# A graph network of four layers on one core: one test behind the first round instead of three, with all the code of the usual case in one line behind it

## The chip, the cores and the metric

The kernel runs on one core of one Trainium2 chip. The metric is the device time of one execution in microseconds (us); the median of some executions is compared. PE is TensorE, DVE is VectorE, ACT is ScalarE, POOL is GpSimd, SP is SyncE.

## What is computed

A graph of 3,125 nodes (64 values each) and 103,125 edges goes through four layers, each on the layer norm of what the layer before left, with a residual. Cut to what matters:

```python
h = relu(layernorm(x)); x = x + L0(h, edges)     # similarity of the two ends of each edge, weighted sums
h = relu(layernorm(x)); x = x + L1(h, edges)     # three propagations with w = deg^-1/2[src] * deg^-1/2[dst]
h = relu(layernorm(x)); x = x + L2(h, edges)     # sum over neighbours, then two 64x64 matrices with relu
h = relu(layernorm(x)); x = x + L3(h, edges)     # gate by sigmoid(edge_attr @ W_edge), mean over edges
```

with, for L3, `out = segment_sum(gate * (x @ W_node.T + b_node)[col], row) / max(count, 1)`.

## The kernel before

The edges are turned into dense blocks of 128 x 3200 between nodes, 25 blocks in all: the counts `c` (used by L1 and L2) and the gates `g` (used by L3). The program has three parts, each a block of five programs, one for each engine, that meet at its start: preparation, a part that orders the edges anew if they are unordered (left out here, by a test), and the last part, from 86 us on, which this case is about.

In the last part each engine first calls its `*_builds` function inside `build()`, then does its share of `layers()`. The building works on windows of 64 edges in each group of nodes. If no group has more than 64 edges, one round is enough; with more, further rounds add to what the first one wrote. How many are needed is counted by DVE (`count_rounds`), written to a table in SBUF and read by each engine into a register (`rounds_of`). The first round is written out in straight code, for all 25 blocks; the further ones are loops. With this data one round is enough.

`plan()` (line 735) writes this for every engine: `one(0)`, then `with eng.If(rounds > 1)` (line 762) around `between`, a loop over `one(r)` and `after`. So in the usual case an engine passes over the code of the further rounds. Behind it each `*_builds` does one tiny operation that raises the semaphore `built` (L897 on POOL, L1033 on ACT, L1219 on DVE, a matmul of two columns on PE). `weights` of the layers, and the loads of the count blocks from the fifth pair on, wait for `built` to be 4.

Then `layers()`: DVE adds what the round left in turned-back banks of PSUM to `xs` (`passed`, L1973; each waits for the semaphore `back`, which PE raises bank by bank), takes the mean (L1797, L1798), centres (`y`, L1799), and with ACT's squares and roots makes the operands of the first propagation (L1803 to L1826, ACT's casts L1706). This is the opening. Then comes the function `paths()`:

```python
def paths(eng, rounds, narrow, wide):
    with eng.If(rounds < 2):
        narrow()
    with eng.If(rounds > 1):
        wide()
```

`narrow()` is the usual case: PE multiplies with count blocks that stay in SBUF in bf16 (L1518), three propagations for L1 and one for L2. `wide()` does the same with blocks in f32 that are fetched in loops. Behind `paths` comes the ending, the same for both: the rest of L2, and L3. There SP loads a row block of gates (L1505, 1.6 MB each), DVE transposes it in squares of 32 (L1870, two operations for a row block), PE multiplies (L1518 in `use(b)`, 16 matmuls a row block), and DVE scales and adds (L2032, L2035), from where SP writes out (L1510, L1512). PE's `first(5, 5)` is its first work in the ending; it waits for ACT's `take(5, 5)` (L1724). So an engine meets three tests: L762, the one around `narrow()` (L1438), and the one around `wide()` (L1440).

The functions that the diff touches, with what calls them:

Of the kernel before, what the change touches and what calls it, by code (L numbers as in the profile page):

```python
# [692 lines left out]
def build(nc, k, table, st, st_dram, deg, rec_dram, whT, rn_row, cap, uD, coef, marks, c16_dram, c_dram, g_dram, prime_dram):  # L693
# [3 lines left out]
    with Mem(nc, "b") as l:  # L697
# [41 lines left out]
        def plan(eng, head, first, step, end, between=None, after=None):  # L739
# [22 lines left out]
            with eng.If(rounds > 1):  # L762
                if between:
                    between()
                with eng.Fori(1, rounds) as r:
                    one(r)
                if after:
                    after()
            return rounds
# [5 lines left out]
        def pool_builds(pool):  # L775
# [120 lines left out]
            plan(pool, head, first, step, end, widen)  # L896
# [30 lines left out]
        def act_builds(act):  # L927
# [104 lines left out]
            rounds = plan(act, head, first, step, end, None, close)  # L1032
            nc.scalar.activation(gate_at[:, 3:4], k["ones"][:, 0:1], ACT.Copy).then_inc(s["built"], 1)  # L1033
            return rounds

        def dve_builds(dve):
# [181 lines left out]
            rounds = plan(dve, head, first, step, end, restart, close)  # L1218
            nc.vector.memset(k["t"][:], 0.0).then_inc(s["built"], 1)  # L1219
            return rounds  # L1220

        def pe_builds(pe):
# [140 lines left out]
            rounds = plan(pe, head, first, step, end, restart, again_back)  # L1363
            mm(ps[:, 7, 0:2], k["zeros16"][:, 0:P], k["zeros16"][:, 0:2], True).then_inc(s["built"], 1)
            return rounds
# [28 lines left out]
def layers(nc, k, builds, deg, xs, c16_dram, c_dram, g_dram, out, w1_in, b1_in, w2_in, b2_in, wn_in, bn_in):  # L1394
    v = nc.vector
    with Mem(nc, "layers") as l:
# [119 lines left out]
        def _(pe):  # L1516
# [118 lines left out]
            paths(pe, builds["pe"](pe), narrow, wide)  # L1635
            def use(b):
                pe.wait_ge(s["read"], SECONDS.index(("node", b // 4)) + 1)
                if b == 0:
                    pe.wait_ge(s["took"], 4 * NP2)
                    for i in range(4):  # L1640
                        mm(ps[:, i, SQ * (WIDTH - 1):SQ * WIDTH], k["zeros16"][:], k["zeros16"][:, 0:SQ], True)
                for i in range(4):
                    if i % 2 == 0:
                        pe.wait_ge(s["squared_off"], 2 * b + i // 2 + 1)
                    for a in range(2):
                        n = SQ * (WIDTH - a)
                        ins = mm(ps[F * a:F * a + F, i, 0:n].rearrange("p (h c) -> p h c", c=SQ), y[:, b, :], gt[b % KEEP][:, i, a:NB:2, :],
                                 b == 0)
                    ins.then_inc(s["used"], 1)

            def back(k_):
                for j in range(4 * k_, min(4 * k_ + 4, WIDTH)):
                    m = P if 2 * j + 1 < NB else F
                    ins = nc.tensor.transpose(ps[:, 4 + k_, P * (j - 4 * k_):P * (j - 4 * k_) + m],
                                              across[0:m, j, :, :].rearrange("p s c -> p (s c)"), k["ident"][0:m, 0:m])
                ins.then_inc(s["back_g"], 1)

            first(5, 5)
            turn(6, 6, "z")
            output(5)  # L1660
            first(6, 6)
            turn(7, 0, "h")
            turn(8, 1, "h")
            node(0)
            output(6)
            use(0)
            node(1)
            turn(9, 2, "h")
            use(1)
            use(2)  # L1670
            node(2)
            turn(10, 3, "h")
            use(3)
            use(4)
            node(3)
            use(5)
            use(6)
            for q in range(4, 7):
                turn(7 + q, q, "h")
                use(3 + q)  # L1680
                node(q)
            for b in range(10, NB):
                use(b)
# [3 lines left out]
            for k_ in range(4):  # L1687
                back(k_)
# [421 lines left out]
```

## Time and profile before

| | us |
|---|---|
| median of 3 runs (970.4 to 977.22) | 972.65 |
| the profiled execution | 970.56 |
| its span, from the first to the last instruction | 968.9 |
| building of the blocks begins | 86.7 |
| first product of the layers | 649.3 |
| last operation of VectorE | 965.3 |

All times in the rows below count from the start of the span. "Idle before" tells how long the engine had nothing to do ahead of a group, and what ended it; "issue" there means that nothing in the profile explains it. PEclk is the clock granted to TensorE as a share of 2.4 GHz: 1.00, or 0.50 for 1.2 GHz.

### The profile page before, as it was taken

The numbers are of one execution on the slowest core, as the hardware profiler recorded it, in microseconds if no ns is written. First come the engines' busy times: TensorE is split into PE (matmuls) and PEld (weight loads), VectorE is DVE, ScalarE is ACT, GpSimd is POOL, SyncE is SP. The second block draws the span as 40 slices with busy tenths as digits, with TensorE's granted clock in tenths as the row PEclk, the third lists the DMA queues.
The fourth block names the chain that finished last, engine by engine and source line by source line (L and its number), as shares of the span: only waits on it lengthen the run. The fifth ranks groups of instructions, "written<-read, shape, count | busy, mean of one in ns | idle before, by whom it ended". The sixth has DMA issues, their size and how long they took to land. (4 is left out here: it accounts for less than half of the span.)

```text
span 968.9 us, 33791 instructions
## 1 busy us (share of the span) xinstructions
PE 824.2 (85%) x14318; PEld 585.6 (60%) x14318; DVE 831.3 (86%) x1187; ACT 611.0 (63%) x2095; POOL 202.1 (21%) x376
## 2 busy tenths in 40 slices
PE   1694659988889988998989898859999998998996
PEld 0561535555555554555555555459999998985543
DVE  8884879999999999999998899755765797798996
ACT  0873558788777877888777787629999952011000
POOL 5826812232222322223222232020000000000000
PEclk9797679999999999999999999979999999997998
DMA  8943237567765776757775567899200000985993
GB/s 195 217 130 56 61 72 170 140 173 180 167 169 138 181 173 166 169 147 188 172 177 144 138 171 171 205 370 396 97 2 2 2 1 1 374 307 179 356 423 94
DMA packets 44059, 161.72 MB, mean 167 GB/s; under 512 B 13892, under 2 KB 16534, under 8 KB 40182
## 3 DMA queue, kind: packets, MB, share of 16 engines
q1 hardware_dynamic: 34054, 133.22, 44.8%
q0 software_dynamic: 8192, 25.07, 13.4%
q8 instruction: 118, 1.93, 0.8%
q10 hardware_dynamic: 1648, 1.11, 0.5%
q14 instruction: 47, 0.39, 0.1%
HBM read 76.00 MB, written 63.72 MB: 144 GB/s over the span
## 5 line engine op out<-in xcount | busy, mean ns | idle before, releaser
L1224 PEld LDWEIGHTS b_ps<-b_mv,b_soh 64*128 64x128 bf16 x9600 | 161.2, 95 | 128.5 <-DVE b_mv L1088 66.4
L1224 PE MATMUL b_ps<-b_mv,b_soh 64*128 64x50 bf16 (+1 forms) x9600 | 184.2, 189 | 61.1 <-DVE b_mv L1088 37.3
L1518 PE MATMUL b_ps<-layers_u,layers_c 128*128 128x192 bf16 x2500 | 210.6, 247 | 9.0 <-DVE layers_u L1826 6.6
L1518 PEld LDWEIGHTS b_ps<-layers_u,layers_c 128*128 128x128 bf16 x2500 | 207.6, 98 | 12.0 <-issue 8.8
L957 ACT ACTIVATE b_c_row<-b_ps 128x300 bf16<-128x300 f32 (+1 forms) x275 | 117.0, 425 | 50.9 <-PE b_ps L1224 48.8
L1088 DVE TENSOR_TENSOR b_mv<-b_mv,b_parts 128x2808 bf16<-128x2808 bf16 x100 | 145.9, 1459 | 1.6
L1715 ACT ACTIVATE k_passed<-layers_c 128x128 bf16<-128x128 bf16 x450 | 131.4, 294 | 0.0
L977 ACT ACTIVATE b_pos<-b_ps,k_coef 128x1024 f32<-128x1024 f32 x100 | 92.8, 928 | 60.6 <-PE b_ps L1224 56.0
L1127 DVE TENSOR_TENSOR b_y<-b_sim,b_ps 128x512 f32<-128x512 f32 (+1 forms) x175 | 109.4, 627 | 18.8 <-PE b_ps L1281 11.6
L1083 DVE TENSOR_TENSOR b_soh<-k_numbers,b_bits 128x2304 bf16<-128x2304 bf16 x100 | 122.8, 1228 | 0.0
L1224 PE MATMUL b_ps<-b_unit,b_wh_b 64*128 64x512 f32 (+1 forms) x350 | 97.8, 601 | 10.9 <-ACT b_fld L943 6.5
L1116 DVE SCALAR_TENSOR_TENSOR b_sim<-b_ps,k_coef,b_pos 128x1024 f32<-128x1024 f32 x100 | 104.4, 1044 | 2.9 <-ACT b_pos L977 2.9
L810 POOL COPY b_bits<-b_fld 128x72 bf16<-128x72 bf16 x100 | 40.3, 403 | 273.5 <-DVE b_mv L1088 273.5
L1224 PE MATMUL b_ps<-b_y,b_u_b 128*64 128x512 f32 (+1 forms) x350 | 93.8, 584 | 0.0
L1870 DVE STREAM_TRANSPOSE layers_c<-layers_c 128x1600 f32<-128x1600 f32 x50 | 88.7, 1817 | 2.0 <-DMA layers_c<-g_blocks 1.4
L1715 ACT ACTIVATION_READ_ACCUMULATOR k_passed<-layers_c 128x1 f32 x450 | 84.5, 188 | 0.0
L1518 PE MATMUL b_ps<-layers_c,layers_y 128*64 128x384 f32 (+1 forms) x400 | 73.4, 518 | 0.0
L1224 PEld LDWEIGHTS b_ps<-b_unit,b_wh_b 64*128 64x128 f32 x350 | 30.5, 187 | 59.8 <-DVE b_sim L1116 36.7
L961 ACT ACTIVATE b_g_row<-b_ps 128x300 f32<-128x300 f32 (+1 forms) x156 | 64.0, 423 | 0.0
L957 ACT ACTIVATE b_a_row<-b_ps 128x300 f32<-128x300 f32 (+1 forms) x143 | 61.6, 431 | 0.0
L961 ACT ACTIVATE head_odd<-b_ps 128x300 f32<-128x300 f32 (+1 forms) x144 | 59.3, 424 | 0.0
L1832 DVE TENSOR_REDUCE layers_y<-b_ps 128x128 f32<-128x384 f32 (+1 forms) x52 | 27.9, 537 | 35.1 <-PE b_ps L1518 34.8
(274 smaller groups left out, 1065.3 us busy)
## 6 DMA issues: line engine op xcount, KB each, us to landing
layers_c<-g_blocks SPq DMA_DIRECT2D x25, 1600.0 KB, 9.2
c_blocks<-b_c_row SPq DMA_DIRECT2D x25, 800.0 KB, 3.6
g_blocks<-b_g_row SPq DMA_DIRECT2D x48, 400.0 KB, 5.5
g_blocks<-head_odd SPq DMA_DIRECT2D x48, 400.0 KB, 5.7
layers_c<-c_blocks SPq DMA_DIRECT2D x12, 1600.0 KB, 18.5
k_passed<-b_sent POOLq DMA_DIRECT2D x24, 768.0 KB, 7.0
prep_attr<-in_edge_attr SPq DMA_DIRECT2D x1, 2842.0 KB
prep_attr<-in_edge_attr SPq DMA_DIRECT2D x2, 1400.0 KB
```

Source lines behind the costliest of these rows:

```text
L810: nc.gpsimd.tensor_copy(out, in_).then_inc(s["doubled"], 1)
L957: nc.scalar.activation(out, src[:, :, at, :, :], ACT.Copy).then_inc(s["evac"], 1)
L961: ins = nc.scalar.activation(by_group[:, j, :, :, lo - SQ * j:hi - SQ * j], src[:, :, 2, :, lo - a:hi - a], ACT.Copy, scale=kept[:, 0:1] i ...
L977: nc.scalar.activation(side(pos, g), read(v, g), ACT.Relu, scale=coef[:, 0:1]).then_inc(s["pos"], 1)
L1083: nc.vector.tensor_tensor(halves(soh[b][:, 0:n, :]), nums(P), twice(1, P), ALU.is_equal)
L1088: nc.vector.tensor_tensor(mv[b][:, 0:n, 1:7, :].rearrange("p n q (h two) -> p n q h two", two=2), hi[:, :, None, :, :].to_broadcast(six), ...
L1116: nc.vector.scalar_tensor_tensor(side(sim[g % 2], g), read(v, g), coef[:, 1:2], side(pos, g), ALU.mult, ALU.add).then_inc(s["sgn"], 1)
L1127: nc.vector.tensor_tensor(y[g % 2][:, here], sim[g % 2][:, here], ps[:, AT + i % 2 if closing(v) else AT, 0:n], ALU.mult).then_inc(s["scal ...
L1224: return nc.tensor.matmul(out, lhsT, rhs, start=start, stop=True, skip_group_check=True)
L1518: return nc.tensor.matmul(out_, lhsT, rhs, start=start, stop=True, skip_group_check=True)
L1715: nc.scalar.activation(junk[:, at % 4, :], blocks[:, b, h * P:h * P + P], ACT.Copy, accum_out=counts[:, b, h:h + 1]).then_inc(s["counted"], 1)
L1870: v.transpose(gt[b % KEEP][:, i:i + 2, :, :].rearrange("p s h c -> p (s h c)"), rows[b % RING][:, i * SQ * NB:i * SQ * NB + n]).then_inc(s ...
```

## The change

`plan()` no longer holds the test: it returns the number of rounds and a function `more` that writes the further rounds. The operation that raises `built` becomes a function `done`. On PE, ACT and DVE all that follows the first round is written inside `paths()`: in its first branch `done`, the opening, `narrow()` and the ending; in its second branch `more`, `done`, the opening, `wide()` and the ending once more. `paths()` itself is as it was. POOL keeps its test behind the first round around `more`, and SP's program keeps its order.

```diff
@@ plan
             rounds = one(0)
-            with eng.If(rounds > 1):
+
+            def more():
                 if between:
                     between()
                 with eng.Fori(1, rounds) as r:
                     one(r)
                 if after:
                     after()
-            return rounds
+            return rounds, more
@@ pool_builds
-            plan(pool, head, first, step, end, widen)
+            rounds, more = plan(pool, head, first, step, end, widen)
+            with pool.If(rounds > 1):
+                more()
@@ dve_builds (act_builds and pe_builds likewise)
-            rounds = plan(dve, head, first, step, end, restart, close)
-            nc.vector.memset(k["t"][:], 0.0).then_inc(s["built"], 1)
-            return rounds
+            def done():
+                nc.vector.memset(k["t"][:], 0.0).then_inc(s["built"], 1)
+
+            return *plan(dve, head, first, step, end, restart, close), done
@@ layers, the vector program (scalar likewise; tensor the same without an opening)
-            rounds = builds["dve"](dve)
-            passed(0)
...
-            paths(dve, rounds, narrow, wide)
-            for b in range(EARLY, 7):
-                square_off(b)
...
+            rounds, more, done = builds["dve"](dve)
+
+            def opening():
+                passed(0)
...
+            def ending():
+                for b in range(EARLY, 7):
+                    square_off(b)
...
+            def whole(path, before):
+                c.n = 0
+                before()
+                opening()
+                path()
+                ending()
+
+            paths(dve, rounds, lambda: whole(narrow, done), lambda: whole(wide, lambda: (more(), done())))
```

How this moves instructions. DVE, behind the last product (`b_y`, 128x128) of the first round, before: the test is followed by the code of further rounds (L1207 is in `restart`), which has some 500 rows in this listing:

```order
L1116 SCALAR_TENSOR_TENSOR b_sim<-b_ps,k_coef,b_pos 128x128
L1127 TENSOR_TENSOR b_y<-b_sim,b_ps 128x128
L762 COMPARE_AND_BRANCH
L1207 TENSOR_TENSOR k_passed<-k_passed,b_fld 128x512 x3
L1207 TENSOR_TENSOR k_passed<-k_passed,b_fld 64x128
L1208 TENSOR_SCALAR b_kept<-b_ps 128x1
```

and the same place now (L1223 is the memset of `done`, L1998 the addition in `passed`):

```order
L1120 SCALAR_TENSOR_TENSOR b_sim<-b_ps,k_coef,b_pos 128x128
L1131 TENSOR_TENSOR b_y<-b_sim,b_ps 128x128
L1444 COMPARE_AND_BRANCH
L1223 MEMSET k_before 128x25
L1998 TENSOR_TENSOR k_xs<-k_xs,b_ps 128x512
L1822 TENSOR_REDUCE layers_mean<-k_xs 128x8
```

The further rounds no longer stand between the last product and the layers. PE, behind the last operation of `narrow()` (the turn of `layers_acc`), before: two branches, and then the code of `wide()`:

```order
L1518 MATMUL b_ps<-layers_w,layers_u 128x64 x4
L1554 MATMUL b_ps<-k_ident,layers_acc 128x128 x2
L1438 UNCONDITIONAL_BRANCH
L1440 COMPARE_AND_BRANCH
L1518 MATMUL b_ps<-k_zeros 128x2 x2
L1633 MATMUL b_ps<-k_ident,layers_wn 128x64
```

and now, where the first work of the ending comes next:

```order
L1524 MATMUL b_ps<-layers_w,layers_u 128x64 x4
L1560 MATMUL b_ps<-k_ident,layers_acc 128x128 x2
L1524 MATMUL b_ps<-layers_u,layers_w 64x256 x2
L1560 MATMUL b_ps<-k_ident,layers_acc 64x128
L1524 MATMUL b_ps<-layers_w,layers_u 128x64 x4
```

No branch stands between `narrow()` and the ending any more. DVE's last operations (L2032, L2035 before; L2060, L2063 now), before:

```order
L2035 TENSOR_TENSOR k_xs<-k_xs,layers_acc 128x512
L2032 TENSOR_TENSOR layers_acc<-b_ps,k_before 128x64
L2035 TENSOR_TENSOR k_xs<-k_xs,layers_acc 128x64
L75 UNCONDITIONAL_BRANCH
```

and now, with the second branch behind them (some 660 rows up to its own end):

```order
L2063 TENSOR_TENSOR k_xs<-k_xs,layers_acc 128x512
L2060 TENSOR_TENSOR layers_acc<-b_ps,k_before 128x64
L2063 TENSOR_TENSOR k_xs<-k_xs,layers_acc 128x64
L1444 UNCONDITIONAL_BRANCH
L1446 COMPARE_AND_BRANCH
L1211 TENSOR_TENSOR k_passed<-k_passed,b_fld 128x512 x3
```

The code that an engine passes over now stands behind its last work.

## Rows read from the trace of the kernel before

**Rows 1.** The page: busy time and share of the span of each engine.

```profile
PE 824.2 (85%) x14318; PEld 585.6 (60%) x14318; DVE 831.3 (86%) x1187; ACT 611.0 (63%) x2095; POOL 202.1 (21%) x376
```

**Rows 2.** The chain of waits in order of time: start, length (us), what.

```profile
632.09 3.20 PE b_ps L1224 x16
635.29 0.69 issue
635.98 0.70 DVE k_xs L1973
...
637.60 3.45 issue
641.74 0.61 DVE k_xs L1973
...
649.34 18.51 PE b_ps L1518 x200
...
871.99 0.39 ACT layers_u L1724
872.38 1.84 issue
...
880.62 0.14 issue
```

**Rows 3.** Timeline of DVE: start, length, line, operation, [idle before <- what ended it].

```profile
630.04 0.29 DVE L1127 TENSOR_TENSOR b_y<-b_sim,b_ps 128x128 f32<-128x128 f32 x1
...
635.99 0.08 DVE L1219 MEMSET k_before<- 128x25 f32 x1
...
873.96 3.57 DVE L1870 STREAM_TRANSPOSE layers_c<-layers_c 128x1600 f32<-128x1600 f32 x2 [0.47 <-DVE k_xs L1858]
...
880.18 0.42 DVE L1849 TENSOR_TENSOR layers_y<-b_ps,layers_bn 128x256 f32<-128x256 f32 x1 [1.88 <-PE b_ps L1518]
```

**Rows 4.** Timeline of PE.

```profile
638.53 0.39 PE L1224 MATMUL b_ps<-k_ident,b_fld 128*128 128x128 f32 x2
...
640.91 0.38 PE L1224 MATMUL b_ps<-k_ident,b_fld 64*128 64x64 f32 x2
645.18 0.19 PE L1224 MATMUL b_ps<-k_zeros 128*128 128x2 bf16 x1 [3.90 <-issue]
...
874.22 0.65 PE L1518 MATMUL b_ps<-layers_u,layers_w 64*64 64x256 f32 x4 [2.27 <-issue]
...
917.37 42.11 PE L1518 MATMUL b_ps<-layers_c,layers_y 128*64 128x416 f32 x240
```

**Rows 5.** Timeline of ACT around the first test.

```profile
636.80 0.75 ACT L988 ACTIVATE b_fld<-b_ps 128x512 f32<-128x512 f32 x2 [7.31 <-PE b_ps L1224]
642.16 0.20 ACT L1033 ACTIVATE b_gate_at<-k_ones 128x1 f32<-128x1 f32 x1 [4.61 <-issue]
```

**Rows 6.** Stretches: length, busy us of each engine, PEclk, DMA share, GB/s.

```profile
509.80:513.20 3.40, 3.40 (x10) 1.34 (x10) 1.86 (x3) 1.71 (x5) 0.56 (x2) 0.50 0.00 0
...
643.00:653.10 10.10, 3.95 (x25) 3.71 (x26) 8.91 (x20) 4.23 (x8) 5.26 (x10) 0.50 0.95 354
...
875.10:885.20 10.10, 8.51 (x41) 5.48 (x42) 7.21 (x11) 2.25 (x6) 0.00 (x0) 0.50 0.47 165
```

**Rows 7.** Timeline at the end, of DVE and of SP's queue.

```profile
951.06 3.57 DVE L1870 STREAM_TRANSPOSE layers_c<-layers_c 128x1600 f32<-128x1600 f32 x2 [0.26 <-DMA layers_c<-g_blocks]
...
965.11 0.23 DVE L2035 TENSOR_TENSOR k_xs<-k_xs,layers_acc 128x64 f32<-128x64 f32 x1
965.39 0.52 SPq L1512 DMA_DIRECT2D out_x<-k_xs  x1
```

**Rows 8.** Stretches with the DMA share at two of the stands and at the end.

```profile
629.00:636.00 7.00, 4.24 (x19) 3.35 (x21) 1.26 (x6) 0.48 (x1) 0.00 (x0) 0.77 0.95 332
...
872.00:874.20 2.20, 0.00 (x0) 0.01 (x1) 1.66 (x6) 0.37 (x1) 0.00 (x0) 1.00 0.00 0
964.00:967.00 3.00, 0.00 (x0) 0.00 (x0) 1.27 (x4) 0.00 (x0) 0.00 (x0) 0.50 1.02 200
```

More of the change, by code:

```diff
@@ L1030, in close @@
                 nc.scalar.activation(gate_at[:, 2:3], k["ones"][:, 0:1], ACT.Copy).then_inc(s["closed"], 1)
-            rounds = plan(act, head, first, step, end, None, close)
-            nc.scalar.activation(gate_at[:, 3:4], k["ones"][:, 0:1], ACT.Copy).then_inc(s["built"], 1)
-            return rounds
+            def done():
+                nc.scalar.activation(gate_at[:, 3:4], k["ones"][:, 0:1], ACT.Copy).then_inc(s["built"], 1)
+            return *plan(act, head, first, step, end, None, close), done
         def dve_builds(dve):
@@ L1361, in again_back, with done @@
                 mm(ps[:, 7, 0:2], k["zeros16"][:, 0:P], k["zeros16"][:, 0:2], True).then_inc(s["closed"], 1)
-            rounds = plan(pe, head, first, step, end, restart, again_back)
-            mm(ps[:, 7, 0:2], k["zeros16"][:, 0:P], k["zeros16"][:, 0:2], True).then_inc(s["built"], 1)
-            return rounds
+            def done():
+                mm(ps[:, 7, 0:2], k["zeros16"][:, 0:P], k["zeros16"][:, 0:2], True).then_inc(s["built"], 1)
+            return *plan(pe, head, first, step, end, restart, again_back), done
         k["back"], k["built"] = s["back"], s["built"]
@@ L1633, in node_weight @@
                 nc.tensor.transpose(ps[:, 4, 0:F], wn[:, :, :].rearrange("p a f -> p (a f)"), k["ident"][0:F, 0:F]).then_inc(s["wnt"], 1)
[L1635 to L1639, printed above, removed]
-                    for i in range(4):
[L1641 to L1683, printed above, removed]
@@ L1690, in _ @@
+            def whole(path, before):
+                before()
+                path()
+                ending()
+            rounds, more, done = builds["pe"](pe)
+            paths(pe, rounds, lambda: whole(narrow, done), lambda: whole(wide, lambda: (more(), done())))
         @block.scalar
@@ L1994, in _ @@
-            rest(2, 0)
-            unscaled(1)
-            rest(2, 1)
-            unscaled(2)
-            paths(dve, rounds, narrow, wide)
-            for b in range(EARLY, 7):
-                square_off(b)
-            output(5)
-            node(0)
-            output(6)
-            centre(6)
-            for b in range(max(EARLY, 7), KEEP):
-                square_off(b)
-            node(1)
-            vary(6)
-            square_off(KEEP)
-            norm(6)
-            node(2)
-            square_off(KEEP + 1)
@@ new lines, in opening @@
+            def opening():
+                passed(0)
+                centre(0)
+                passed(1)
+                centre(1)
+                vary(0)
+                passed(2)
+                norm(0)
+                vary(1)
+                rest(0, 0)
+                passed(3)
+                rest(0, 1)
+                norm(1)
+                centre(2)
+                rest(1, 0)
+                vary(2)
+                rest(1, 1)
+                norm(2)
+                unscaled(0)
+                rest(2, 0)
+                unscaled(1)
+                rest(2, 1)
+                unscaled(2)
@@ L2038, in four_layers, with whole @@
+            def whole(path, before):
+                c.n = 0
+                before()
+                opening()
+                path()
+                ending()
+            paths(dve, rounds, lambda: whole(narrow, done), lambda: whole(wide, lambda: (more(), done())))
 def four_layers(nc, x, src, dst, edge_attr_16, edge_weight, edge_weight_n2, L0_gnn_W, L0_gnn_b, L0_gnn_deg_coeff,
```

192 lines of the change are left out of this document (119 added, 73 removed).

## The prediction

> **What bounds the kernel now.** I read the page first, then the chain of waits in order of time, then the timeline of each engine around the two places where a test stands, then the granted clock there, and last the end of the program. TensorE (PE) and VectorE (DVE) are both busy for 85 to 86% of the span [rows 1], so nothing large is idle; the question is what the tests themselves cost, and the chain names it. It has two stretches of "issue", in which the engine waited for nothing that the profile shows, that are far longer than the 0.14 us which a hand-over elsewhere takes (the one at 880.62): 3.45 us on DVE at 637.60 and 1.84 us on PE at 872.38, and a smaller one of 0.69 us at 635.29 [rows 2]. All three lie just behind a place where an engine leaves out code. At the first test (one round: `rounds > 1` is false) each of PE, ACT and DVE passes over the body of further rounds. DVE ends its last product of the round at 630.04 + 0.29 = 630.33, and the next thing in its program, a memset that waits for nothing, runs at 635.99: 5.65 us [rows 3]. It then does three operations and stands again for 3.45 us. ACT stands 4.61 us before its `built` operation [rows 5], PE 3.90 us before its own [rows 4]. At the second place, behind `narrow()`, PE passes over `wide()` and stands 2.27 us by its timeline (1.84 on the chain, since ACT's 0.39 at 871.99 lies beside it), DVE only 0.47 us [rows 3].
>
> The order of the instructions tells how far each goes: DVE's first pass leaves out some 500 rows of its listing, its second under 100; PE's first leaves out about 880 rows, nearly all of them groups of matmuls. Far costs 3.9 to 5.65 us where the DMA engines are full, and 2.27 us at 872, where they are idle [rows 8]; near costs 0.47 us. The Trainium skill has a reason for it, in "Runtime: NRT & Kernel Launch", section "Instruction fetch mechanics": a taken branch to a target outside the two pages of code at hand has to fetch the page by DMA before the engine goes on. The trace agrees, by those numbers, and the rule speaks against a part of the change too: it would have each of PE, ACT and DVE fetch once more at the very end. What that costs by the rows is worked out below.
>
> **The change, part by part.** No matmul, activation, vector operation or transfer is added or removed; SyncE's and GpSimd's programs keep their order. For PE, ACT and DVE the test is now `rounds < 2`, and behind it `done()`, the opening, `narrow()` and the ending stand in one row, so the engine only walks on.
>
> (1) The first test. DVE no longer stands until 635.98 nor again at 637.60. Its first turned-back bank is ready when PE's 16 matmuls end, 632.09 + 3.20 = 635.29, and with 0.14 us of hand-over DVE begins at 635.43, 0.55 earlier. With the 3.45 us gone too, its first `y` would start 4.0 us earlier, at 637.05, and the next addition at about 637.7. But that addition waits for PE's second bank, whose last matmul ends at 638.53 + 0.39 = 638.92 [rows 4]. So what is late next is PE: the addition starts at 639.06 in place of 641.74, and the gain is 2.7 us of the 4.0. From there to the first product at 649.34 the chain goes from DVE to ACT and back, and each step keeps its distance. ACT is no obstacle: its two sends end at 637.55, and without its stall it has `y` to square from then on. PE's third and fourth bank end by 641.29, before they are wanted. PE's stall of 3.90 is hidden in any case, as it waits for DVE until the product; but `built` (raised by PE last, at 645.18) comes some 4 us earlier, and with it the loads of pair 4 on and the ten small loads of weights: nobody waits for those. So 2.7 us. Bounds: 0, if the chain is held by something that I take for free, and 4.0, if PE's banks too came sooner. The value rests on a row, so I take 2.7.
>
> The clock at the first products is no term. PE falls to 0.50 behind its last bank and is at 0.50 until 653.1, some 3.8 us into the products [rows 6]. It will idle from 641.3 to 646.7 in place of 649.3, long enough to fall the same; how much of the products is slow then may be 1 or 2 us more or less either way.
>
> (2) The second place. PE waits for ACT's operation (871.99 + 0.39) and a hand-over: 1.84 - 0.14 = 1.7 us. Behind it stands work of PE itself; the last part of it, 240 matmuls from 917.37 on, runs for 42.11 us without a gap to 959.48 [rows 4]. DVE's wait of 1.88 us at 880.18 is for PE, so DVE moves too, and with it the loads that its transposes release. At the end DVE has finished its transposes at 951.06 + 3.57 = 954.6 [rows 7], PE its products at 959.5; 16 matmuls make one row block, so a block takes 42.11 / 15 = 2.8 us, half of it behind the block's second transpose. With DVE as the bound PE would end at 954.6 + 1.4 = 956.0, so PE may gain about 3.4 us on DVE before DVE or the loads bound the stretch. So the 1.7 us arrive. Bounds: 0 and 2.1 (all of 2.27 less a hand-over).
>
> (3) The clock behind the second place. PE is at 0.50 for 10.1 us from 875.1, with 8.51 us of work in it [rows 6]; it fell after having stood 2.27 us and done little. Without the stand PE is still busy only about half of the time until its steady products, by my estimate from the lengths of its small groups there, but it comes to them 1.7 us sooner. If it never falls, half of 8.51 is won, 4.3 us; if it stays as low as before, 0. A fall in the middle of steady work lasts 3.4 us [rows 6]; with that in place of 10.1, 6.7 us at full rate, 84% busy, win 2.8 us, and a part of it is ACT's and DVE's steps. I take 2.1, half of the upper end.
>
> (4) The end. Now DVE, ACT and PE pass over the second branch behind their last work: on DVE `restart`, a whole further round and `wide()`, some 660 rows. PE and ACT end by 962, so theirs is hidden. DVE ends at 965.11 + 0.23 = 965.34, and what covers its jump is SyncE's last write, issued at 965.39, to the end of the span at 968.9: 3.56 us [rows 7, 8]. At the price of PE's quiet jump (2.27) nothing is added, at that of DVE's own first one (5.65) it is 2.1, and with a second stand such as that at 637.60 it is 5.5. The DMA engines are as full until 967 as at DVE's first jump [rows 8], with nothing left to move soon after; I take 1.0 us, between the first two, with the ends 0 and 5.5.
>
> (5) Reading the number and comparing twice instead of three times, and one untaken test less on PE, ACT and DVE: under 0.1 us beside waits.
>
> Sum: 2.7 + 1.7 + 2.1 - 1.0 = 5.5 us. The profiled execution took 970.56 us (span 968.9 and 1.7 around it), so 965.1; the median of the runs shown is 2.1 us above it, and moved by that the forecast is 967.2 us.
>
> **The rivals.**
> (a) The clock stays at full behind the second place: 2.7 + 1.7 + 4.3 - 1.0 = 7.7 us, 965.0 us. For it: the idle piece before the fall is gone. Against it: PE is still half idle for 7 us.
> (b) The clock is low as long as before: 2.7 + 1.7 - 1.0 = 3.4 us, 969.2 us.
> (c) On the other side: the end jump of DVE is a long one in two parts, 5.65 + 3.45 = 9.1 us from 965.34, 5.5 us beyond the end of the span, against 4.4 won by (1) and (2) alone: 1.1 us slower, 973.8 us. It decides from 3.56 + 4.4 = 8.0 us of jump. For it: it goes further than DVE's first. Against it: the second stand at 637.60 was under full loads from memory, and behind this jump only a few instructions are left. The page's rule says that there is a fetch, and its length comes from these rows.
> (d) The change doesn't do what it says: the stands come with the loading of code for layers whichever way it is reached, and appear at the same places in a straight line. Then nothing is won, and nothing much lost at the end: 972.6 us. Against it: DVE's near jump cost 0.47, and PE goes through 200 products in a line, 18.51 us, without such a stand [rows 2].
>
> **How the numbers follow.** Forecast 0.42, (a) 0.20, (b) 0.18, (c) 0.08, (d) 0.12. The range goes from (a) with a free end, 964.0, less 1.5 for the spread of the runs (they lie 6.8 us apart), to (d): 962.5 to 972.8. About 1% (9.7 us) is what can be told from no change. Faster by over 1% is below 962.9, which needs (a), a free end and some luck with the clock at the first products: 0.1. Slower by over 1% is above 982.4, which no case reaches alone: 0.03. The rest, 0.87, is within 1%.
>
> **What would show it.** In the profile of the changed kernel: the memset of `done()` on DVE should stand within 0.2 us of the last product of the round; no "issue" over 0.3 us between it and the first product of the layers; the second addition of DVE should start 0.1 to 0.2 us behind PE's second bank, and the first product 16.3 us behind the end of DVE's last product of the round, in place of 649.34 - 630.33 = 19.0 (a number near 19 speaks for (d)). PE's matmul behind the second turn should start 0.1 us after ACT. The clock of the 12 us behind that tells the forecast from (a) and (b). At the end, the distance from DVE's last operation to the span's end, 3.56 us before, tells (c). The prediction is wrong if the straight line stands too, or if that last distance grows beyond 8 us.

## The result, and the profile after

The changed kernel takes 970.38 us (median of 20 runs, 965.47 to 977.84), the kernel before in the same runs 973.66 (20 runs, 970.4 to 979.42). The ratio is 0.9962 [0.9944, 0.9981]: 3.7 us less, give or take 1.8, which is within 1%. The ratios here and below are formed from fast runs alone (some executions fall into a slower state), so they can differ a little from the quotient of the medians. The forecast was a gain of 5.5 us, to 967.2; it started from 972.65, the median of the first 3 runs of the kernel before, which over 20 runs is 973.66. The profiled execution of the changed kernel took 968.39 us (span 966.7), that of before 970.56 (968.9).

Some 2.2 us of span say little by themselves, since the end of the building moves from one execution to the next: in the twelve profiles of full kernels here DVE's last product of the round ends between 628.5 and 638.3, with the same work in front of it. So I measure from there, in four lengths that add up with it to the span:

| us | before | after | |
|---|---|---|---|
| end of DVE's last product of the round | 630.33 | 631.47 | |
| from there to the first product of the layers | 19.01 | 14.32 | -4.69 |
| to PE's first work of the ending | 224.88 | 225.19 | +0.31 |
| to the end of DVE's last operation | 91.12 | 92.24 | +1.12 |
| to the end of the span | 3.56 | 3.48 | -0.08 |

The lengths give a gain of 3.3 us, and the building of this execution ended 1.1 us later, which leaves the 2.2 us of span. That the medians differ by 3.3 us too (973.66 and 970.38) is no more than agreement within the 1.8 us of the interval: these are two single executions, and stretches of low clock, as shown below, come and go in them and move a length by 1.6 or 1.7 us each.

**The first test.** The timeline of DVE after the change (start, length, line, operation, [idle before <- what ended it]), against [rows 3]:

```profile
631.18 0.29 DVE L1131 TENSOR_TENSOR b_y<-b_sim,b_ps 128x128 f32<-128x128 f32 x1
631.42 0.08 DVE L1223 MEMSET k_before<- 128x25 f32 x1
...
636.54 0.69 DVE L1824 TENSOR_TENSOR layers_y<-k_xs,layers_mean 128x512 f32<-128x512 f32 x1
638.10 0.69 DVE L1998 TENSOR_TENSOR k_xs<-k_xs,b_ps 128x512 f32<-128x512 f32 x1 [0.86 <-PE b_ps L1229]
```

The memset, which waited 5.66 us, stands right behind the last product. The second stand of 3.45 us is gone too, and DVE waits for PE's second bank, as predicted. PE's timeline, against [rows 4]:

```profile
640.37 0.18 PE L1229 MATMUL b_ps<-k_zeros 128*128 128x2 bf16 x1
...
645.79 5.37 PE L1524 MATMUL b_ps<-layers_u,layers_c 128*128 128x192 bf16 x48 [5.24 <-DVE layers_u L1851]
651.96 0.26 PE L1524 MATMUL b_ps<-layers_u,layers_c 128*128 128x192 bf16 x1 [0.80 <-DMA layers_c<-c_blocks]
```

The reader sees two things. PE's `built` matmul, which stood 3.90 us, follows on its bank. And 5.4 us into the products a wait begins that the kernel before did not have: 0.80 us for a block of counts. The chain of waits tells where that block comes from (start, length, what):

```profile
627.80 0.39 SPq L1487
...
628.24 2.45 SPq L1487
630.74 1.60 SPq L1487
632.38 19.53 DMA layers_c<-c_blocks
651.91 0.05 issue
651.96 12.71 PE b_ps L1524 x152
```

It is the fourth pair of blocks. SP issues these loads behind its last work for the building, and the fourth pair lands 24.1 us behind the first issue. PE comes to it some 5 us sooner, counted from the end of the round, than in the kernel before, where its 200 products ran in one piece [rows 2]: there the fourth pair landed about 24 us behind SP's first issue as well, at 650.8, and PE came to it some 4 us later.

**The code that is fetched.** The profile's list of DMA queues has packets of kind "instruction". In 630.4 to 650 of the kernel before:

```profile
q1 hardware_dynamic: 1248, 7.40, 97.4%
q8 instruction: 2, 0.03, 0.7%
q14 instruction: 5, 0.04, 0.5%
```

In the stretch that answers to it after the change, 631.5 to 651.5, these are all the queues that moved anything:

```profile
q1 hardware_dynamic: 1237, 7.33, 95.6%
q0 software_dynamic: 332, 0.17, 6.6%
```

Seven packets of code before, none now. (Over the whole execution it is 165 before and 159 now: code in a straight line is fetched too.) Around the second place (870.5 to 875) there were three before (two of them at 870.8 and 871.1, ahead of PE's stand) and no packet of any kind after.

**The second place.** PE behind the last operation of `narrow()`, after:

```profile
870.98 0.65 PE L1524 MATMUL b_ps<-layers_u,layers_w 64*64 64x256 f32 x4 [0.47 <-ACT layers_u L1738]
```

and DVE:

```profile
871.62 0.43 DVE L1883 SCALAR_TENSOR_TENSOR k_xs<-layers_y,k_xs 128x256 f32<-128x256 f32 x1
872.09 3.57 DVE L1895 STREAM_TRANSPOSE layers_c<-layers_c 128x1600 f32<-128x1600 f32 x2
...
877.34 0.42 DVE L1874 TENSOR_TENSOR layers_y<-b_ps,layers_bn 128x256 f32<-128x256 f32 x1 [0.92 <-PE b_ps L1524]
```

ACT ended at 870.92, so PE's gap of 1.85 is 0.06. DVE's wait of 1.88 is 0.92.

**The clock.** Five stretches of the changed kernel (length, busy us of each engine with its instructions, granted clock, DMA share, GB/s):

```profile
632.80:636.20 3.40, 3.36 (x23) 2.52 (x24) 1.27 (x2) 0.26 (x1) 0.00 (x0) 1.00 0.97 343
645.00:648.40 3.40, 2.61 (x17) 2.44 (x18) 3.26 (x8) 0.65 (x2) 1.21 (x3) 0.50 1.03 375
808.80:812.20 3.40, 3.40 (x23) 3.24 (x22) 3.06 (x11) 0.00 (x0) 0.00 (x0) 0.50 0.00 0
873.80:883.80 10.00, 7.67 (x32) 4.58 (x32) 8.07 (x12) 1.28 (x3) 0.00 (x0) 0.50 0.46 165
884.00:890.00 6.00, 6.00 (x41) 3.81 (x41) 5.39 (x7) 0.69 (x2) 0.00 (x0) 1.00 0.77 269
```

and of the kernel before:

```profile
632.80:636.10 3.30, 3.30 (x14) 2.48 (x15) 0.12 (x2) 0.00 (x0) 0.00 (x0) 0.50 0.99 365
```

PE's clock was at 1.2 GHz around its first bank before and at 2.4 after: 3.3 us held 14 matmuls there, and 3.4 us hold 23 now. Behind the second place it is low for as long as before (10 us) with the stand gone, and a new low stretch lies at the first products of the fourth propagation (that of L2). That one is priced by two rows. Before, on PE, at full clock:

```profile
811.77 14.43 PE L1518 MATMUL b_ps<-layers_u,layers_c 128*128 128x192 bf16 x173 [2.66 <-DVE layers_u L1826]
```

and after:

```profile
808.68 15.51 PE L1524 MATMUL b_ps<-layers_u,layers_c 128*128 128x192 bf16 x166 [2.67 <-DVE layers_u L1851]
```

0.0934 us for one product against 0.0834, over 166 of them 1.7 us.

**The end.** DVE's last operation, after, ends at 963.22, and 3.48 us follow it:

```profile
963.00 0.22 DVE L2063 TENSOR_TENSOR k_xs<-k_xs,layers_acc 128x64 f32<-128x64 f32 x1
```

The queues in 963.3 to 966.9, after:

```profile
q1 hardware_dynamic: 1494, 0.37, 53.4%
q14 instruction: 2, 0.02, 1.2%
```

In 963.3 to 968.9 of the kernel before there is no packet of code. So the last jump does fetch, two packets of 8 KB, and the final write covers it. The first of them moves at 964.4 to 964.6, some 1.3 us behind DVE's last operation. Experiment 8 will show that DVE goes on 1.8 to 2.0 us behind such a packet; by that estimate the jump is over at about 966.4, with only 0.3 us of the span left to cover it.

### The profile page after: what moved, and what is told of

Read it like the earlier page. It is cut to its first block and busy times, and to the rows that moved or that the text cites. A ratio compares the mean times of both kernels' runs of the same rounds, so it can differ in the third digit from the quotient of the medians.

```text
span 966.7 us, 33789 instructions
## 1 busy us (share of the span) xinstructions
PE 821.4 (85%) x14318; PEld 582.1 (60%) x14318; DVE 831.7 (86%) x1187; ACT 611.2 (63%) x2095; POOL 201.6 (21%) x376
## 3 DMA queue, kind: packets, MB, share of 16 engines
q8 instruction: 115, 1.88, 0.8%
## 5 line engine op out<-in xcount | busy, mean ns | idle before, releaser
L1229 PE MATMUL b_ps<-b_unit,b_wh_b 64*128 64x512 f32 (+1 forms) x350 | 98.7, 607 | 10.7 <-ACT b_fld L946 6.6
L1524 PE MATMUL b_ps<-layers_c,layers_y 128*64 128x384 f32 (+1 forms) x400 | 74.1, 521 | 0.0
```

The costliest lines, as they stand in the source:

```text
L1229: return nc.tensor.matmul(out, lhsT, rhs, start=start, stop=True, skip_group_check=True)
L1524: return nc.tensor.matmul(out_, lhsT, rhs, start=start, stop=True, skip_group_check=True)
```

## The experiments

The experiments are compared with the kernel before in the same runs: 974.47 us (35 runs) for the first four, 974.89 (22 runs) for the next four. The last three (968.93, 972.19 and 971.73 us) have one run each, with the kernel before at 978.65 in its one run beside them, so only their profiles are read. "First length", "second length" and "third length" are the three in the middle of the table above. Each comes from one profile of a kernel, and low stretches of the clock lie in some of them.

**1. The ending behind both branches.** On PE, ACT and DVE:

```diff
             def whole(path, before):
...
                 path()
-                ending()
             paths(eng, rounds, lambda: whole(narrow, done), lambda: whole(wide, lambda: (more(), done())))
+            ending()
```

> The first test is gone as in the change, but the ending stands once, behind both branches, so all of further rounds and wide() is passed over between narrow() and the ending. Theory (the stand is the price of code passed over, not of the test): from the end of DVE's last product of the round to the first product of the layers about 14.3 us, as in the changed kernel (before: 19.0). At the second place PE stands 2 to 3 us; DVE, which stood 0.47 us there when it passed over fewer than 100 rows, now passes over some 630 and stands 2 us or more; ACT too. Time between before and the change, 1 to 3 us under before. Rival (a test costs a fixed time): DVE stands 0.5 us there as before. Rival (only loading of the layers' code costs): about 19 us at the first place.

976.58 us (12 runs), ratio 1.0013 [0.9981, 1.0046]; first length 14.35, as the change's. At the second place, on PE:

```profile
872.62 0.65 PE L1524 MATMUL b_ps<-layers_u,layers_w 64*64 64x256 f32 x4 [1.86 <-issue]
```

and on DVE:

```profile
875.95 3.57 DVE L1895 STREAM_TRANSPOSE layers_c<-layers_c 128x1600 f32<-128x1600 f32 x2 [3.64 <-issue]
```

PE's stand is back. DVE's went from 0.47 to 3.64: its second jump, near before, now passes over the further rounds as well. The second length is 227.20 and the third 94.31, 2.0 and 2.1 above the change's: counted from the kernel before that is 2.3 and 3.2 more, against the 4.7 won ahead of them. In the second length PE's stand accounts for 1.8 us and a longer wait for the fourth pair (1.22 in place of 0.80) for 0.4; in the third, DVE's stand and a longer stretch of low clock (13.7 us) are not told apart. The expectation, 1 to 3 us under the kernel before, missed: what the first place gave was worth nothing here once the code passed over was only moved to the second.

**2. The second test alone removed.** The first stays where the kernel before has it:

```diff
-            def whole(path, before):
-                before()
-                opening()
+            with eng.If(rounds > 1):
+                more()
+            done()
+            opening()
+
+            def whole(path):
                 path()
                 ending()
-            paths(eng, rounds, lambda: whole(narrow, done), lambda: whole(wide, lambda: (more(), done())))
+            paths(eng, rounds, lambda: whole(narrow), lambda: whole(wide))
```

> The first test stays as it was, the ending is written into both branches. Theory: about 19 us at the first place, at the second PE starts within 0.2 us of ACT's operation (before: 1.84), so 1.7 us faster than before, ratio 0.998. Rival (the change's gain is all at the second place): ratio 0.996 as for the whole change.

973.37 us (12 runs), ratio 0.9991 [0.9966, 1.0017]. The first length is 19.02 and DVE stands as before (5.66 ahead of the memset, 3.46 at 640.90). PE's gap at the second place is 0.05, the clock is low for 6.8 us behind it, the second length is 224.23 and the third 91.13. The second place alone is worth 1 us by the medians, which the interval does not tell from nothing. So the first place carries most of the gain; experiment 4 shows it from the other side.

**3. No branch at all.** The usual case written alone, so this kernel leaves out what unusual data would need:

```diff
-            paths(eng, rounds, lambda: whole(narrow, done), lambda: whole(wide, lambda: (more(), done())))
+            whole(narrow, done)
```

> The changed kernel with the second branch left out on PE, ACT and DVE (so the code for more than one round is missing there), hence no jump at the end. Theory from the changed kernel's profile (3.48 us from DVE's end to the span's end, as before): the end jump is covered, and the time is that of the change, ratio 0.996, with 3.3 to 3.6 us behind DVE's last operation. Rival, the prediction's term of 1.0 us: 2.5 us behind DVE's last operation, and 1 us faster than the change.

969.81 us (12 runs), ratio 0.9955 [0.9931, 0.9979], against 0.9962 of the change: no difference that can be measured. DVE's last operation is 3.59 us from the end of the span, 3.48 in the change. The last jump costs nothing that shows. In this execution the clock was low in the banks (6.8 us from 634.0); the first length is 17.23, and from PE's first bank to the first product it took 15.78 us, against the change's 12.95. The packets of code and the stands are absent as in the change; what differs is that clock.

**4. The kernel before with a short body behind the first test.** This kernel leaves out the loop over further rounds, nothing else:

```diff
             with eng.If(rounds > 1):
                 if between:
                     between()
-                with eng.Fori(1, rounds) as r:
-                    one(r)
                 if after:
                     after()
```

> The kernel before with all its three tests; only the loop over further rounds inside the first test is left out (so it can't do a second round), which leaves a body of 1 to 30 instructions to pass over. Theory of distance: DVE, ACT and PE stand under 0.6 us each at the first test, 14.3 to 15.5 us from the end of the round to the first product, 3 to 4 us faster than before; the second place unchanged (PE 1.8 to 2.3 us). Rival (the test itself costs): 19 us.

968.92 us (12 runs), ratio 0.9961 [0.9928, 0.9993]. The test is made, and passed over, exactly as before; but DVE's memset follows at once, no engine stands, and no packet of code moves from 626.5 to 648. The first length is 15.93, 1.6 above the change's, with 3.4 us of low clock in the banks. At the second place, with its long body, PE stands as before:

```profile
871.20 0.65 PE L1516 MATMUL b_ps<-layers_u,layers_w 64*64 64x256 f32 x4 [1.78 <-issue]
```

So the price is that of the distance, not of the test. And with the second place as it was, the ratio is the change's: it is the first place that pays.

**5. TensorE kept busy at the second place.** The change, with 38 small matmuls of zeros in PE's gaps, into a bank that nobody uses then:

```diff
+            def keep_busy(n):
+                for _ in range(n):
+                    mm(ps[:, 0, 0:P], k["zeros16"][:], k["zeros16"][:], True)
...
+                pe.wait_ge(s["took"], 4 * NP2 - 3)
+                keep_busy(6)
                 first(5, 5)
...
+                keep_busy(4)
```

The 4 stand behind `turn(6)`; 6, 14 and 8 more follow behind `turn(7)`, `turn(8)` and `node(0)`.

> The changed kernel, with 38 small matmuls of zeros (into a free bank of PSUM) on PE in its gaps behind the second place. If the fall of the clock there costs as the rows say, PEclk stays at 1.00 from 870 to 885 us, and PE's first matmul of the ending to DVE's last operation takes about 89 us in place of 92.2 (before: 91.1): 3 us faster than the change, ratio to before about 0.993. Rival (DVE or the loads bound the end, so that the clock is worth nothing): 91 to 92 us with the clock at 1.00.

969.14 us (11 runs), ratio 0.9948 [0.9924, 0.9972]. The building ended late here (638.27), the first length is 15.70 with the clock low in the banks, and PE's first work of the ending is at 878.05, so this stretch answers to the one at 873.8 above:

```profile
880.85:890.85 10.00, 8.87 (x79) 5.95 (x78) 8.79 (x13) 1.68 (x4) 0.00 (x0) 1.00 0.46 165
```

The clock is 2.4 GHz throughout, and the third length is 88.94, 3.3 us under the change's. The ratios (0.9948 and 0.9962) lie only 1.4 us apart, inside their intervals, so it is the length that shows the saving and not the runs.

**6. The first blocks of the layers loaded sooner.** The change, with SP's last four stores of the building put behind the first four loads:

```diff
-            gated_out(NB - 1, 0, 4, slice(1, 4, 2))
+            return lambda: gated_out(NB - 1, 0, 4, slice(1, 4, 2))
...
+                        last_store()
```

The last line stands in SP's `narrow()`, where the four loads that do not wait for `built` have been issued.

> The changed kernel, with SP's last four stores of gates moved behind the loads of the first four pairs of count blocks. Theory (the products now wait for the fourth pair, 0.80 us in the changed kernel and 1.22 with the shared ending, a wait that was not there before): the loads are issued 1 us or more sooner, the wait is gone, 0.5 to 1 us faster than the change. Rival (the loads are bound by memory, not by their issue): the fourth pair lands when it did, no gain.

970.30 us (12 runs), ratio 0.9946 [0.9920, 0.9973]. SP's queue:

```profile
619.13 2.63 SPq L1488 DMA_DIRECT2D layers_c<-c_blocks  x4
621.80 5.32 SPq L910 DMA_DIRECT2D g_blocks<-b_g_row  x4
```

and PE:

```profile
646.49 18.33 PE L1526 MATMUL b_ps<-layers_u,layers_c 128*128 128x192 bf16 x200 [5.24 <-DVE layers_u L1853]
```

The 200 products run without a break and the wait of 0.80 is gone. The second length is 223.00 against 225.19, but 1.7 us of that is the low stretch of the fourth propagation, which this execution does not have. And something is paid ahead of it: the first length is 17.56 against 14.32. PE's first bank begins 2.09 us behind the end of the round in place of 1.37, since the load that it waits for (`k_passed` from `b_sent`), now beside the loads moved ahead, takes 12.3 us in place of 11.6; the rest goes with 6.8 us of low clock in the banks. The runs do not tell this kernel from the change.

**7. Both, and TensorE kept busy ahead of the first products.** 5 and 6 together, and:

```diff
+                keep_busy(70, 7)
```

These 70 stand between `done()` and `narrow()` and write to bank 7.

> The changed kernel with both: PE kept busy by small matmuls of zeros, 70 of them between the end of the round and the first product, and 38 behind the second place, and the loads sooner. If the gains add: the first products run at PEclk 1.00 (1 to 2 us), the ending at 1.00 (3 us), the wait for the fourth pair stays at 0 to 2 us as the products come to it sooner; 4 to 5 us faster than the change, ratio to before 0.991. Rival (what is won at the first place is taken by the wait for the pair): 3 us.

965.71 us (6 runs), ratio 0.9889 [0.9844, 0.9934]: faster than the kernel before, and its interval lies just below the change's [0.9944, 0.9981], which was measured in other runs. PE's first products, after 1.32 us of idling where the change has 5.24:

```profile
648.67 16.66 PE L1526 MATMUL b_ps<-layers_u,layers_c 128*128 128x192 bf16 x200 [1.32 <-DVE layers_u L1864]
```

16.66 us for the 200 where the kernel before took 18.51 [rows 2]. Second length 222.84, third 88.96: 5.6 us under the change's two, 3.3 of them at the ending. But the first length is 17.02, 2.7 above the change's, so that the three together are 2.9 us under it. Of the 2.7, 1.6 go with a low stretch in the banks, and 1.1 with a first bank that comes later. PE's first bank in this kernel:

```profile
634.10 0.46 PE L1229 MATMUL b_ps<-k_ident,k_passed 128*128 128x128 f32 x2 [3.30 <-DMA k_passed<-b_sent]
```

and in the change:

```profile
632.84 0.46 PE L1229 MATMUL b_ps<-k_ident,k_passed 128*128 128x128 f32 x2 [2.23 <-DMA k_passed<-b_sent]
```

PE waits 3.30 us for the load of `k_passed` here and 2.95 in 6, the two with the count blocks moved ahead, and 2.17 to 2.61 in the other ten profiles. The moved loads take back part of what they give; there is no run of the two gaps filled without them.

**8. Jumps alone.** A kernel of its own, which computes nothing of the reference. DVE copies tiles of 128x800, marks with a memset, passes over n memsets behind a false test, marks again. The nine sizes come first with quiet DMA engines and then while SP streams:

```python
for size in SIZES:
    work(5)
    c(v.memset(mark[:, 0:1], 0.0))
    with dve.If(r > 1):
        for _ in range(size):
            v.memset(body[:], 0.0)
    c(v.memset(mark[:, 1:2], 0.0))
    work(8)
```

> Computes nothing of the reference: it measures DVE's jump by itself. Nine jumps over 16, 64, 128, 192, 256, 384, 512, 768 and 1024 instructions that are never executed, once with idle DMA engines and once while SP streams from memory. Theory of distance (code at hand or not): under 0.5 us for 16 and 64, and one level, 2 to 4 us, for 512 and more, whatever the number; under load 3.5 to 6 us. Rival (time grows with the number): 1024 costs twice 512. Rival (load doesn't matter): both passes alike.

The idle time ahead of the second mark, in us:

| n passed over | 16 | 64 | 128 | 192 | 256 | 384 | 512 | 768 | 1024 |
|---|---|---|---|---|---|---|---|---|---|
| quiet | 0.30 | 0.63 | 0.60 | 2.87 | 2.99 | 2.83 | 2.85 | 3.06 | 2.87 |
| DMA share 0.97, 395 GB/s | 0.59 | 0.28 | 0.59 | 5.57 | 6.19 | 6.18 | 6.27 | 6.23 | 6.42 |

Two of the sizes as the timeline of DVE shows them, 128 and 192, quiet, and 192 and 1024 with the stream:

```profile
64.91 0.06 DVE L53 MEMSET mark<- 128x1 f32 x1 [0.60 <-DVE mark L49]
...
75.91 0.06 DVE L53 MEMSET mark<- 128x1 f32 x1 [2.87 <-issue]
...
180.95 0.06 DVE L53 MEMSET mark<- 128x1 f32 x1 [5.57 <-issue]
...
252.90 0.06 DVE L53 MEMSET mark<- 128x1 f32 x1 [6.42 <-issue]
```

A jump has two prices, near (up to 128) and far (from 192 on), and beyond that the count doesn't matter. The far one about doubles when the DMA engines are full. (The expectation of under 0.5 us for the near ones was low: 64 took 0.63.) Each size was taken once quiet and once loaded, at one place in the program; whether the step would lie elsewhere for code placed otherwise is not shown. In the list of queues from 73.0 to 75.9, inside the first far one, stands one packet of code:

```profile
q14 instruction: 1, 0.01, 1.0%
```

The packet moves at 74.0 to 74.1, 1.0 us behind the first mark and 1.9 us ahead of the second. With the stream, over 192, it moves at 178.9 to 179.0: 3.6 us behind the first mark and 2.0 ahead of the second. DVE's two stands in the kernel before look alike: packets at 634.1 and 639.1, DVE going on at 635.98 and 641.05. So what the load lengthens is the time until the packet moves. The Trainium skill has a rule for it in "Runtime: NRT & Kernel Launch", section "Instruction fetch mechanics": a taken branch to code outside the two pages at hand waits for a fetch by DMA. This row and the packets of the kernel before agree.

**9 to 11. One engine alone keeps its jumps.** The edit of 2, on one engine each, the others as the change has them.

> The changed kernel, but DVE alone keeps the jump at the first test. Theory (DVE's stand carries the first place): from PE's first turned-back bank to the first product 15.5 us or more (12.95 in the changed kernel with the clock at 1.00 there, 17.25 before). Rival (any one engine's stand costs the whole): the same in all three of these runs.

DVE alone: it stands 5.48 us ahead of the memset and 3.44 at 640.03; first length 18.81, third 91.14. The whole loss of the first place is back. From first bank to first product it took 17.47.

> The changed kernel, but ACT alone keeps the jump at the first test: it stands 4.6 us from its last send, at about 637.4, and so squares the first group at 642.2 in place of 637.3. DVE's sum of these squares was at 640.36 and now waits: 2.3 us lost, from the bank to the product 15.3 us. If the prediction's word that ACT is no obstacle held with ACT's jump kept, 12.95.

ACT alone, the timeline of ACT:

```profile
645.25 0.20 ACT L1036 ACTIVATE b_gate_at<-k_ones 128x1 f32<-128x1 f32 x1 [4.63 <-issue]
```

and of DVE:

```profile
646.00 0.69 DVE L1830 TENSOR_REDUCE layers_var<-layers_acc 128x8 f32<-128x512 f32 x1 [1.64 <-ACT layers_acc L1712]
```

ACT's stand holds DVE for 1.64 us, where 2.3 were expected. First bank to first product is 16.31, with 3.4 us of low clock in the banks; 4, 5 and 7, which have that stretch and no stand, took 14.39 to 14.57.

> The changed kernel, but PE alone keeps the jump at the first test: it stands 3.7 to 3.9 us while DVE and ACT prepare the operand, so it is covered: 12.95 us from the bank to the product with the clock at 1.00 (up to 1.6 more if it is at 0.50 in the banks), and the time that of the change.

PE alone, the timeline of PE:

```profile
647.63 0.18 PE L1229 MATMUL b_ps<-k_zeros 128*128 128x2 bf16 x1 [3.87 <-issue]
649.11 1.12 PE L1524 MATMUL b_ps<-layers_u,layers_c 128*128 128x192 bf16 x6 [1.30 <-DVE layers_u L1853]
652.32 17.55 PE L1524 MATMUL b_ps<-layers_u,layers_c 128*128 128x192 bf16 x194 [2.09 <-issue]
```

The stand of 3.87 is hidden: first bank to first product is 12.95, exactly the change's. But a second stand of 2.09 follows among the products, from 650.2 on, and a packet of code moves ahead of it, at 649.6. In the change PE waits 0.80 there for the fourth pair, here that wait is gone, and the second length is 225.43 against 225.19.

The three together: DVE's stands carry the loss of the first place, ACT's would be worth some 1.6 without DVE's (with the banks at low clock, as here), and PE's first is free, with a second behind it that shows once the products come sooner.

## Why the prediction was right and wrong

**(1) The first test: right in mechanism, and in size at equal clock.** The second addition starts where PE's second bank ends, as worked out, and the stands of DVE are gone. From the first bank to the first product it is 17.25 us before and 12.95 after, 4.3 in place of 2.7, and 0.4 more is a shorter wait for the first bank (1.76 and 1.37 behind the end of the round). The 1.6 beyond is the clock in the banks. The first bank's 16 matmuls begin at 632.09 in the one kernel and 632.84 in the other and take 3.2 us at 1.2 GHz, 2.0 at 2.4 (the next matmul starts at 634.79); the six products behind them take 1.73 and 1.29. That stretch of low clock is in nine of the twelve profiles, with and without the change's code; the change's own, 1 and 11 lack it, and have 12.95 all three. Of those with 3.4 us of it there, the kernel before, 2 and 9 took 17.25, 17.60 and 17.47, and 4, 5 and 7, which have no stand, 14.55, 14.39 and 14.57: 2.7 to 3.2 us, the size forecast. The upper bound had "if PE's banks too came sooner", and in the one profile they did; that is luck: the stretch is absent and present alike in kernels with the change's code. ACT was called no obstacle; that holds without its stand, and experiment 10 puts 1.64 us on it with the stand.

**"Nobody waits for those": the step of (1) that failed.** The loads were weighed only for how late `built` released them. The one that mattered does not depend on `built`: the fourth pair, which lands some 24 us behind SP's first issue before and after, and to which PE now comes some 5 us sooner. It cost 0.80 us. Experiment 6 moved the loads and the wait went, with a later first bank as the price.

**The clock at the first products: no term, and right as far as it went.** It is at 0.50 for 3.4 us (645.0 to 648.4) and 2.6 us of that lies in the products, against 3.8 us before. In the other profiles without matmuls of zeros ahead of it, it lasts 6.8 us, 2.8 to 6.1 us of that from the first product on, with and without stands.

**(2) The second place: right.** PE's gap went from 1.85 to 0.06; 1.7 were predicted. The end-to-end gain is smaller: experiment 2 has 1 us, within its noise.

**(3) The clock behind it: wrong, +2.1 forecast, -1.1 measured.** The step took the stand of 2.27 us for a part of what lets the clock fall, and gave back half of the loss without it. The clock falls 2.7 us behind PE's first work of the ending with no stand there, and stays low for 10.2 us, as in the rival (b). In all ten profiles of full kernels without matmuls of zeros it falls there, for 6.8 to 13.7 us. The third length is 91.12 and 91.19 in the two with PE's stand and DVE's short one (before, and 4), and in the seven without a stand 91.13 to 92.24, on average 91.8. The stand itself does not decide it: what goes with the third length is where the low stretch ends. It ends 10.7 to 11.2 us behind PE's first work of the ending in the kernel before, 2, 4 and 9, which have 91.1 to 91.2 us, and 12.6 to 12.9 us behind it in the change, 3, 6, 10 and 11, which have 91.9 to 92.2. 2 and 9 have no stand there and give nothing back; the change reaches 1.8 us further into the steady products than the kernel before. What the fall itself costs is shown by experiments 5 and 7, where the clock does not fall: their third lengths, 88.94 and 88.96, are 3.3 us under the change's and 2.2 to 3.3 us under those of the nine profiles other than 1. Rival (a) put 4.3 on it. What sets where the stretch begins and ends stays open.

**A term that the sum did not have.** The first products of the fourth propagation have a low stretch of 3.4 us and 1.7 us of loss in the change, and none in the kernel before. It is in six of the twelve profiles (from 807 to 812), with stands at the first test (2, 9) and without (the change, 1, 4, 7), so it does not go with the stands, and one profile of before could not show it. With the 0.8 of the fourth pair it more than eats the 1.8 of the second place in the second length: 225.19 after 224.88.

**(4) The end: -1.0 forecast, 0 measured.** The step knew what covers the jump (the final write, 3.56 us) and put its price between a quiet one and DVE's loaded one. The packets show that the fetch is made, and by the estimate above it takes some 3.2 us, just inside the cover; the distance from DVE's last operation to the end is 3.48 to 3.62 us in the eight profiles with a jump there and 3.51 to 3.59 in the four without (before, 1, 3, 4). Rival (c) wanted 8.0 us of jump, and there is no sign of it.

**Rival (d) is refuted** by the first length, 14.32 against the 19 it needed, by the memset at 631.42, and by the packets: in a straight line code is fetched too, but no engine stands for it.

In sum, -4.69 + 0.31 + 1.12 - 0.08 = -3.3 us against the forecast's -5.5. By terms: 2.7 and 1.7 arrived; 2.1 of clock came out as -1.1; the end cost nothing in place of 1.0; the fourth pair took 0.8; and the low stretches that come and go gave 1.6 in the banks and took 1.7 in the fourth propagation. The whole came nearer to rival (b), 3.4 us, than to the forecast, but not by (b)'s sum: (b) has the low clock of the ending right, and a cost of the last jump that was not there. That two stretches of low clock, which no term had, almost cancel in these two profiles is luck.

## What to carry to other kernels

Look for "issue" of 2 to 6 us at one operation behind a branch: the code passed over is too long. Put rare code behind the end of the usual one, where the last write covers its jump (here with 0.3 us to spare, by the estimate above), and test once. When such a stand goes, ask which transfer and which stretch of low clock now comes next: in the two profiles 0.8 and 1.1 us were taken back of the 4.4 that the two places gave. Moving four loads and filling PE's idle gaps with matmuls of zeros won more (ratio 0.9889 in place of 0.9962), and the moved loads made an earlier one later. And compare several profiles before a difference under 2 us is given a cause: the clock alone moved single lengths by 1.6 or 1.7.

## What the runs showed of the hardware

A jump that DVE takes over 192 memsets or more costs 2.8 to 3.1 us quiet and 5.6 to 6.4 with a DMA share of 0.97; over 128 or fewer 0.3 to 0.6, loaded or not. From 192 to 1024 the cost does not grow with the distance. Under load DVE stood a second time, 3 operations behind the landing, for 3.44 to 3.46 us, in each profile where its first jump over the long body was kept (before, 2 and 9). That stand has a packet of its own (at 639.1 in the kernel before); why it follows so soon stays open. Packets of code stand in the list of DMA queues, and help to tell a stand for code from one for a semaphore: DVE went on 1.8 to 2.0 us behind its packet, quiet or loaded, and PE 2.5 to 3.1 us (2.5 for the packet at 642.6 of the kernel before, 3.1 for that at 871.1), so a packet can lie ahead of the stand.

TensorE's clock fell behind the second place in all ten profiles whose PE waited among small groups there, and in neither of the two with 38 small matmuls of zeros in the gaps; the third length is 88.9 to 89.0 us there, and 91.1 to 94.3 in the ten.
